# Decoder kernel: the opening's first key rows on two queues, and work moved at three stage turns

### What does this kernel compute?

```python
x = norm(x + hyena_conv(x, ...))                        # layer 0
x = norm(x + linear_xattn(x, ctx, ...))                 # relu features: kv = sum k' v, out = q' kv / q' k_sum
x = norm(x + moe_top2(x, wg, w1, w2))                   # 8 experts
x = norm(x + ternary_attention(x, ...))                 # layer 1
x = norm(x + grouped_xattn(x, ctx, Wq, Wk, Wv, ...))    # 16 query heads, 4 key heads, rms norm of q and k
x = norm(x + moe_top6(x, ...))                          # 16 experts
```

### Which lines change?

Opening: SyncE issues one copy of the first group's high key rows and ScalarE the other; the low part of the weights and of the first context group goes from GpSimd to VectorE; GpSimd's memsets of `kvbd` and `up` go behind the low key rows; VectorE waits for `kvbd` only in slot 13. End of the linear layers: the logits of tiles 0 and 1 stand before the last `attend`, those of 2 and 3 after it, the others after `output`. End of the top-2 experts: the transposes of `x_rows` into `x_chan` are left out (the ternary attention reads `x_rows`). Start of the queries: the passes that read only the tokens' high halves go first, before the wait for the low halves.

```diff
-            def high_keys(i, g):
+            def high_keys(i, g, copies=range(2)):
...
-                    for n in range(2):
+                    for n in copies:
...
-            high_keys(0, 0)
+            high_keys(0, 0, (0,))
             high_keys(0, 1)
...
-            pool.memset(env.ones[:, :], 1.0)
+            pool.memset(env.ones[:, :], 1.0).then_inc(ticked, 1)
...
-            pool.sem_inc(ticked, 1)
-            pool.wait_ge(w_own, 1)
-            pool.tensor_tensor(wl[:, :], w32[:, :], wh[:, :], ALU.subtract).then_inc(w_ready, 1)
-            split(0, 0)
-            pool.memset(kvbd[:, :, :, :], 0.0).then_inc(bd_zero, 1)
             pool.wait_ge(w_own, 2)
             pool.tensor_tensor(ml[:, :, :], mask[:, :, :], mh[:, :, :], ALU.subtract).then_inc(w_own, 1)
+            pool.wait_ge(c_ready, 1)
             split(0, 1)
+            low_keys(0, 0)
             split(0, 2)
+            low_keys(0, 1)
+            pool.memset(kvbd[:, :, :, :], 0.0).then_inc(bd_zero, 1)
             pool.memset(up[:, :, :], 0.0).then_inc(pads_zero, 1)
-            low_keys(0, 0)
-            low_keys(0, 1)
...
+            pe.wait_ge(first_loaded, 32)
+            logits_of(env, pe, 8, 0, range(0, 2))
             attend(NT - 1)
-            pe.wait_ge(first_loaded, 32)
-            logits_of(env, pe, 8, 0, range(0, 3))
+            logits_of(env, pe, 8, 0, range(2, 4))
             attended(NT - 1)
             output(NT - 1)
-            logits_of(env, pe, 8, 0, range(3, NT - 1))
+            logits_of(env, pe, 8, 0, range(4, NT - 1))
...
             for c in range(2):
                 keys(0, 0, c)
+            act.wait_ge(kt_hi, 2)
+            for pair in range(4):
+                act.dma_start(kk[PC:2 * PC, 0, pair, :, :], kh[pair * PC:(pair + 1) * PC, 0, :, :]).then_inc(kk_ready[0], 16)
             context(0, 2)
...
+            v.wait_ge(w_own, 1)
+            v.tensor_tensor(wl[:, :], w32[:, :], wh[:, :], ALU.subtract).then_inc(w_ready, 1)
+            v.wait_ge(c_hi, 1)
+            v.tensor_tensor(cl[:, :, group(0)], c32[:, :, group(0)], ch[:, :, group(0)], ALU.subtract).then_inc(c_ready, 1)
             v.wait_ge(wf_hi, 1)
...
-            v.wait_ge(bd_zero, 1)
...
+                if s == NTT + 1:
+                    v.wait_ge(bd_zero, 1)
...
-            if not last:
-                transpose_pe(env, pe, norm, env.x_rows, (0, 1))
...
-            if not last:
-                transpose_copy(env, act, norm, env.x_chan, (0, 1))
...
+            def project_first():
+
+                for low in range(2):
+                    if low:
+                        pe.wait_ge(split_ready, KD)
+                    for f in range(2):
+                        passes = [(k, a) for k in range(KD) for a, b in THREE if b == low]
+                        for n, (k, a) in enumerate(passes):
+                            m = pe.matmul(ps[:, f, 0:N], weights(a, k, 0), tokens(low, k, f),
+                                          start=(not low and n == 0), stop=(low == 1 and n == len(passes) - 1),
+                                          skip_group_check=True)
+                        if low:
+                            m.then_inc(q_ps, 1)
...
-            pe.wait_ge(split_ready, KD)
+            project_first()
             pe.wait_ge(one_ready, 1)
             for h in range(GH + 2):
-                if h < GH:
+                if 0 < h < GH:
```

### What does the profiler show before the change?

One profiled execution on the slowest core, in us unless ns is written; L12 is line 12 of the kernel. 1 busy time (PEld: TensorE's weight loads), 2 busy tenths in 40 slices (PEclk: granted clock), 3 DMA queues, 4 the chain that ended last, 5 costly groups with the idle time before them and its releaser, 6 DMA issues. The chain is left out here.

```text
span 2297.0 us, 58050 instructions
## 1 busy us (share of the span) xinstructions
PE 2111.7 (92%) x24253; PEld 1667.1 (73%) x24318; DVE 1575.0 (69%) x3108; ACT 1185.7 (52%) x2152; POOL 1562.3 (68%) x1366
## 2 busy tenths in 40 slices
PE   6988889999879569899999999999999999988997
PEld 4666667777745346688888888888888888865554
DVE  5899898777746785566766766666667667664334
ACT  5767676777611327555555555555555555521111
POOL 5334334333235437799999999999999999973664
PEclk9999999999979779999999999999999999998999
DMA  6454554545341100000000000000000000101441
GB/s 182 138 152 127 162 173 134 161 124 161 84 132 52 56 1 28 34 29 29 29 2 29 29 29 29 29 5 26 29 29 29 29 22 9 30 24 49 153 122 35
DMA packets 91466, 156.15 MB, mean 68 GB/s; under 512 B 14673, under 2 KB 70702, under 8 KB 91206
## 3 DMA queue, kind: packets, MB, share of 16 engines
q1 hardware_dynamic: 85062, 140.14, 20.0%
q0 software_dynamic: 6144, 12.30, 2.2%
HBM read 89.94 MB, written 25.58 MB: 50 GB/s over the span
## 5 line engine op out<-in xcount | busy, mean ns | idle before, releaser
L2340 DVE SCALAR_TENSOR_TENSOR gc_s<-ps,gc_rk,shared_low 128x224 f32<-128x224 f32 x768 | 304.8, 446 | 227.4 <-PE ps L2162 223.8
L545 POOL TENSOR_TENSOR ll_cl<-ll_c,ll_ch 128x1000 bf16<-128x1000 f32 x48 | 106.3, 2214 | 345.6 <-ACT ll_ch L806 345.6
L2083 POOL TENSOR_TENSOR gc_pl<-gc_s 128x896 bf16<-128x896 f32 x192 | 322.1, 1692 | 7.8 <-ACT gc_s L2286 7.7
L2275 ACT ACTIVATE x_chan<-ps,cols 128x512 f32<-128x512 f32 (+1 forms) x192 | 130.0, 677 | 344.4 <-PE ps L2128 344.3
L2179 PE MATMUL ps<-gc_vf,gc_s 128*112 128x129 bf16 x1536 | 286.5, 225 | 0.0
L2179 PE MATMUL ps<-gc_vf,gc_pl 128*112 128x129 bf16 x1536 | 284.3, 222 | 0.0
L2140 PE MATMUL ps<-shared_w,shared_raw 128*128 128x128 bf16 x4608 | 283.6, 218 | 0.2 <-ACT gc_kf L2276 0.2
L2179 PE MATMUL ps<-gc_vl,gc_s 128*112 128x128 bf16 x1536 | 283.7, 219 | 0.0
L2140 PEld LDWEIGHTS ps<-shared_w,shared_raw 128*128 128x128 bf16 x4608 | 270.6, 96 | 13.6 <-ACT gc_kf L2276 0.6
L2128 PE MATMUL ps<-shared_raw,shared_w 128*128 128x512 bf16 (+1 forms) x1088 | 261.5, 375 | 8.6 <-POOL gc_vf L2067 5.2
L2286 ACT ACTIVATE gc_s<-gc_s 128x896 f32<-128x896 f32 x192 | 183.0, 953 | 146.3 <-DVE gc_s L2374 143.4
(11 more groups left out here) (286 smaller groups left out, 5486.4 us busy)
## 6 DMA issues: line engine op xcount, KB each, us to landing
ll_c<-in_ctx_t SPq DMA_DIRECT2D x48, 500.0 KB, 6.7
ll_kk<-ll_kh SPq DMA_DIRECT2D x384, 62.5 KB, 2.4
shared_raw<-ctx_split SPq DMA_DIRECT2D x32, 750.0 KB, 5.4
ll_kk<-ll_kl POOLq DMA_DIRECT2D x192, 62.5 KB, 2.3
ctx_split<-ll_ch SPq DMA_DIRECT2D x48, 250.0 KB, 6.1
ctx_split<-ll_cl SPq DMA_DIRECT2D x48, 250.0 KB, 6.7
e_wtb<-e_rows SPq DMA_DIRECT2D x16, 448.0 KB, 5.2
shared_raw<-e_rows SPq DMA_DIRECT2D x8, 448.0 KB, 5.1
```

Of the source, the lines that this page charges most:

```text
L2083: pool.tensor_tensor(pl[:, h, lo:hi, :], s[:, h, lo:hi, :], high_of(h, lo, hi, 0, QN), ALU.subtract).then_inc(p_ready, 1)
L2340: m = v.scalar_tensor_tensor(s[:, k % 2, t, :].rearrange("p (a q) -> p a q", q=S), ps[:, SC_BANK[j % 2], o:o + QN].rearrange("p (a q) -> p ...
```

### How fast was the old version?

| | |
|---|---|
| median of 3 runs | 2301.66 us (2297.78 to 2302.22) |
| profiled execution, time | 2298.78 us |
| its span | 2297.0 us |
| PE / DVE / ACT / POOL busy | 92% / 69% / 52% / 68% |
| mean granted TensorE clock | 0.963 |
| start of the first feature product | 28.17 us |

### What did the forecast say?

The prediction took the kernel as one long chain of stages, with PE the engine the rest follows where the change acts. Gains of 5 + 1 + 2 + 2.2, about 10 us, gave 2291.5 us, range 2286.5 to 2297.

### Faster or slower?

Change in run time: -0.6%.

The kernel after the change took 2284.42 us in the median of four runs (2281.13 to 2286.45) against 2300.54 us for the kernel before in the same runs: a ratio of 0.994, with a 95% interval of 0.9922 to 0.9957, which is 10 to 18 us less. Measured once more in six runs it took 2289.41 us against 2299.82, ratio 0.9957 (0.9942 to 0.9973), 6 to 13 us less.

What follows compares the result with a forecast made beforehand.

Steps and rivals of the forecast that it cites:

- Opening: At the kernel's start: features start near 23.2 us after the change instead of 28.17, a gain of 5 us.
- the following slots keep PE busy, so I expect the shift to last: In the slots after the first feature product: PE stays busy, so the 5 us gained at the opening last.
- the forecast had 17.7: At the opening: high key rows start near 17.7 us, are issued by 20.5 and landed by about 23.
- The two queues: At the opening: high rows, four on each queue, land by about 23 us; low rows, no longer behind memsets, about then too.
- The fear named as the strongest other side: At the opening: ACT's issues and late third context conversion hold up first slots, losing 5 us; about 2303 us; no separate chance.
- Logits: At the end of the linear layers: moved logits fill part of PE's 1.63 us wait before L724, about 1 us.
- Transposes: At the end of the top-2 experts: without them the stage ends with x_rows at 757.45, not ACT at 759.49; 2 us.
- Query passes: At the start of the queries: passes on the high halves fill the 2.35 us of DVE's split, about 2.2 us.

### Why was the prediction right, and which terms were not?

The forecast was 2291.5 us, 10 us less, as the sum of four local gains: 5 us at the opening (first key rows on two queues, low key rows ahead of GpSimd's memsets), 1 at the logits moved ahead of the last `attend`, 2 at the dropped transposes, 2.2 at the query passes moved ahead of their wait. The kernel got faster, by ratios of 0.994 and 0.9957 in two measurements, 14 and 10 us; the first median, 2284.42, lies below the forecast's lower end of 2286.5, while the second, 2289.41, lies inside the range. **The main cause is that sum, and most of it is the three turns (logits, transposes, query passes): with them alone the kernel took 0.9968 of its time (7.4 us less), with the opening alone 0.9987 (3 us, an interval of 0 to 6), and the product, 0.9955, is the whole as it was measured the second time.** Two of the four terms had the wrong size, in opposite directions; that the total came so close to the forecast is in part luck.

- *Opening, forecast 5 us at the first feature product, to last.* It was 4.1 us (28.17 to 24.09), and 1.9 us at the first state copy, where VectorE takes over the first context's sums: 65.05, 65.97 and 66.95 us in three traces with the whole opening changed, mean 65.99, against 67.65, 67.89 and 68.06 without, mean 67.87. The step that failed is "the following slots keep PE busy, so I expect the shift to last". The shift was already smaller at its start, by the keys: TensorE started 1.23 us earlier, but it came to full speed no earlier than before (17.54 us from the start of the span, before 17.10), so it ran more passes at half speed and its first two key products ended only 0.4 us earlier; the high rows were issued from 18.45 instead of 18.85, where the forecast had 17.7. Then, in the first context, TensorE was not kept busy: between 25 and 70 us it waited ten times for VectorE's low parts of the features, 5.3 us in all (4.1 before). Behind one of these waits, about the tenth slot, its clock fell to half level in all four traces with the changed order, and in the four without it did not. Up to the end of that wait the whole gain was there (51.22 for 55.30, 4.1 us); behind the stretch at half level 2.6 us were left (63.01 for 65.61), so the fall cost 1.5 us. The rows are below.
- *The two queues.* The forecast gave both paths, high rows on two queues and low rows ahead of the memsets, as needed. That was right: with the second queue added alone the feature product came at 30.53 us, later than the 28.17 of before, and with the order changed and one queue at 25.03. But the order is worth 3.1 us and the queue, on top of it, 0.9. The fear named as the strongest other side, that ScalarE's issues delay the third context conversion, is real: 2.88 us of delay, which cost 2.4 us with the queue alone and nothing that the trace shows where the low rows stood ahead of the third split.
- *Logits, forecast 1 us.* 17.64, 17.70, 17.57 and 18.26 us from the last state copy to the top-2 experts with them moved, 18.55, 18.18, 18.48 and 19.02 without: 0.8 us on average. The moved matmuls fill the wait, 0.74 us are left of 1.63.
- *Transposes, forecast 2 us.* From the last variance of the top-2 experts to the first reduction of the ternary attention, 5.89 us (5.90 in one trace) became 3.87 in every trace: 2.0 us. The ternary attention behind it took 100.0 to 101.3 us without the transposes and 99.0 to 100.3 with them, so up to a microsecond may be given back there; the ranges overlap, and no run here settles it.
- *Query passes, forecast 2.2 us.* It was 3.2: 29.7 us for the stage in four traces, 32.9 in the mean of three without. The forecast priced only the 2.35 us that TensorE waited for VectorE's split. Not seen was the clock: before, TensorE stood still for 4.13 us and then ran some 16 passes at half level (0.50 and 0.51 granted over 5.97 us); with the eight moved passes in the wait it was granted 1.00 from their first one on. Eight spare matmuls in the same place, with no useful work moved, gave 2.0 of the 3.2 us, in one trace; they ran at half level themselves, so how the 3.2 us divide between the clock and the moved work is known only roughly.
- *The rest of the 12.3 us between the two profiled spans* (2297.0 and 2284.7) is variation as far as the traces show. The stretch from the first to the last state copy took 568.20 us in the profile of before and 564.5, 564.5 and 565.2 in three others with the same instructions there; the top-2 experts took 2 us more or less with their granted clock, with the change and without it; and the program from the mask load of the grouped context to its end, which no part of the change touches, varied between 1356.0 and 1361.8 us.

The sum from the traces is 1.9 + 0.8 + 2.0 + 3.2 = 7.9 us; the second measurement's interval, 6.2 to 13.3 us, holds it, and the first one's, from 9.9, does not. Whether the missing 2 us are variation or a gain that no stretch shows stays open.

### What carries over to other kernels?

Where an engine waits for two streams, look at both before paying for one: a second DMA queue alone made this start 2.4 us later, because its issues sat on an engine that the other stream needed. Price a wait of TensorE by the wait and by the matmuls behind it that run at half clock; here spare passes in the wait, whose results are overwritten, gave 2.0 of the 3.2 us. Before adding the gains that two traces show, compare a stretch that the change doesn't touch: here single stretches moved by 2 to 6 us of themselves, as much as any part of the change.

### What was not expected of the hardware?

TensorE's clock did not follow its own start. In the kernel before its first passes came to full rate here:

```profile
16.78 0.49 PE L610 MATMUL ps<-ll_cl,ll_wh 128*128 128x500 bf16 x1
...
17.10 0.38 PE L610 MATMUL ps<-ll_ch,ll_wl 128*128 128x500 bf16 x1
```

after a start at 13.91. In the kernel after, the pass of 0.49 us stands at 17.21 and the one of 0.38 at 17.54, after a start at 12.68: eleven passes had been done at the lower rate in place of seven, 1.7 us more. In the four traces with the old opening it was six to eight passes, in the four with the changed opening ten to thirteen, so little of the earlier start reached the keys.

And it fell behind waits of equal length in one kernel and not in the other. The kernel after, in its timeline and windows:

```profile
51.22 0.44 PE L630 MATMUL ps<-ll_wf,ll_kk 96*125 96x128 bf16 x4 [2.04 <-DVE ll_fl L932]
...
52.30 0.62 PE L607 MATMUL ps<-ll_ch,ll_wh 128*128 128x500 bf16 x1
```

```profile
51.80:55.10 3.30, 3.29 (x12) 1.76 (x13) 2.19 (x5) 1.15 (x3) 0.42 (x1) 0.52 0.38 107
```

and the kernel before at the same place:

```profile
55.30 0.44 PE L633 MATMUL ps<-ll_wf,ll_kk 96*125 96x128 bf16 x4 [2.05 <-DVE ll_fl L931]
...
56.18 0.38 PE L610 MATMUL ps<-ll_ch,ll_wh 128*128 128x500 bf16 x1
```

```profile
55.90:59.20 3.30, 3.30 (x42) 2.65 (x42) 3.02 (x7) 2.63 (x8) 0.40 (x1) 1.00 0.39 107
```

A wait of 2.04 us was followed by half level (0.52 granted, 1.2 of 2.4 GHz), one of 2.05 us by full level. In the three other traces with the changed opening the same place showed 0.53, 0.55 and 0.60, in the three others without it 1.00, so it goes with the changed opening and is not chance alone; what decides it, no run here tells. The next wait of TensorE over half a microsecond, for ScalarE, shows the cost, in the kernel after and then in the kernel before, 11.8 us and 10.3 us later:

```profile
63.01 0.44 PE L652 MATMUL ps<-ident,z 128*128 128x128 f32 x2 [0.58 <-ACT x_chan L829]
```

```profile
65.61 0.44 PE L655 MATMUL ps<-ident,z 128*128 128x128 f32 x2 [0.58 <-ACT x_chan L831]
```

The Trainium skill (TensorE: Matmul & The Clock Gate, "What's actually happening") calls the number of matmuls at the lower level "run-variable" for one and the same kernel. The traces agree: the kernel after ran eleven of its first passes at the lower level in one trace and twelve in another, and its top-2 experts took 98.12 us in the first (granted 1.00 from 672.05 to 679.05) and 100.37 in the second (0.79 from 674.11 to 681.11).
